# One score tile in three masked by VectorE instead of TensorE and ScalarE, in a fused attention kernel

## The chip, the cores and the metric

The kernel runs on one core of a Trainium2 chip. The metric is the device time of one launch in microseconds. In the profile PE is TensorE's matmul, PEld its weight load, DVE is VectorE, ACT is ScalarE, POOL is GpSimd, SP is the engine that issues most DMAs. PSUM is the memory that TensorE writes its products to; a bank holds 512 fp32 values on each of 128 partitions.

## What is computed

A sequence of 64 image tokens (from 16x16 patches, through two noisy linear layers and a projection) and 512 text tokens of width 128, for 16 batches. A layernorm, linear attention with a decay, a residual, a second layernorm and a second residual follow. (The last block of the reference looks for one-hot marks and adds to columns beyond the width of 128 only, so that what is left of it is adding the normalised value to the input.) The attention, cut to what matters:

```
qkv = x @ qkv_w.T + qkv_b
q = (elu(q) + 1) / sqrt(E);  k = elu(k) + 1
log_lambda_cum = clip(cumsum(log(0.9 + 0.1 * sigmoid(x @ decay_w.T + decay_b))), -50, 50)
k_decayed = k * exp(-log_lambda_cum);  q_decayed = q * exp(log_lambda_cum)
memory_state = cumsum(k_decayed (x) v)
num = q_decayed . memory_state
den = q_decayed . cumsum(k_decayed) + 1e-6
out = (num / den) @ out_w.T + out_b
out * rsqrt(mean(out * out) + 1e-8) * norm_scale
```

There are 8 heads of E = 16. q and k are positive, so every product q.k ("score") is positive too; within a chunk of 64 tokens only the scores of a key that is not later than the query may count.

## The kernel before

Two batches (a pair) are worked on side by side: tokens of one lie on partitions 0 to 63, tokens of the other on 64 to 127. A pair has 9 chunks of 64 tokens. A **tile** is one chunk of both batches (128 rows), a **group** is three tiles (j = 0, 1, 2), and there are 24 groups, three to a pair. The attention is done by chunks: a running state (`S`, keys times values so far) gives the part of earlier chunks, and 64x64 scores the part inside the chunk. The decay is folded into the values and the denominator (`vp`).

Every engine has its own program, written out by hand in a fixed order, and waits for the others by counting semaphores. The main loop runs over steps c = 0 to 23 (TensorE's over 0 to 22, with the last written out). Step c does the attention of group c, makes x^T, v, q and k of the next groups (n = c + 1, a = c + 2, b = c + 3), and finishes earlier ones (m = c - 1, e = c - 2, t = c - 3, f = c - 4).

What the text below calls by name:
- `scores(c, j)` (L346 to L373): TensorE multiplies k by q spread over the heads (L365; four products of 64x64 weights and 256 columns, fp32, each two instructions in the trace) into `bankVS`. Then it adds the mask: four bf16 products of the identity with `neg_b` (L370), which add -3e38 where the key is later than the query.
- `relu_scores(c, j)` (L638): ScalarE reads the two banks (128x512), sets what is negative to zero, and writes `A[j]`. `intra` (L410) multiplies `A[j]` by `vp`. All three tiles use the same PSUM space, so `scores` of a tile waits for the pass over the tile before (`s_A`, one count for each tile).
- `turn_x(a)` (L480, L487): transposes of the normalised input `xn`; they follow the scores of tile 1. `xn` is written by GpSimd (L1098).
- VectorE, in a step: `out_moments` and `out_spread` of group f, `gate(n)`, `copy_state(c, 0)`, `open_q(n)`, `copy_state(c, 1)`, `sums_before(n)` (L923: L927 or L929, then L933), `divide(m)` (L941: L944, L946; for which `open_sums(c)` waits on TensorE), `add_residual(t)` (L887: L894), `ahead_moments(b)` (L869: L818), `open_k(n)` (L911: L913), `clip(n)` (L936: L938, waits for TensorE's `cumulate(n)`), `ahead_spread(b)` (for which GpSimd's `xn` waits), `copy_state(c, 2)`, `weigh_v(n)`, `mean_square(e)`.
- ScalarE, from the end of a step to the next: `decay_k(n)` (L652: L654; waits for `clip(n)`), two squares of `square(e)` with their reads (L644), then `copy_ktok` of the next step (L656: L658; waits for TensorE's `turn_k`, L541), which writes `ktok` out of `bankX`. `make_q` (L504, L510) writes its product into the same bank and waits for `copy_ktok`.

TensorE's order in step c is `turn_k(c)`, `make_v(n)` (L500), `make_q(n)`, `add_state(c, 0)` (L443), `scores(c, 0)`, `intra(m, 1)`, `intra(m, 2)`, `add_state(c, 1)`, `scores(c, 1)`, `turn_x(a)`, `project(e)`, `make_k(n)`, `scores(c, 2)`, `open_sums(c)`, `intra(c, 0)`, `add_state(c, 2)`, `cumulate(n)`, `inter(c)`, `turn(m)`.

Of the kernel before, what the change touches and what calls it, by code (L numbers as in the profile page):

```python
# [9 lines left out]
ALU = mybir.AluOpType  # L10
ACT = mybir.ActivationFunctionType

P = 128
# [4 lines left out]
HB = H // 2  # L18
E = D // H
C = 64  # L20
TEXT = 512
CHUNKS = (C + TEXT) // C
TILES = 3
# [36 lines left out]
def build(nc, txt, patches, cst_in, wts_in, noisy_w, noisy_sw, cols_in, rows_in, eo_in, out):  # L60
    with ExitStack() as ctx:
        def sb(name, shape, dt=F32):
            return ctx.enter_context(nc.sbuf_tensor(name, shape, dt))
# [4 lines left out]
        def sem(name):  # L68
            return ctx.enter_context(nc.semaphore(name))
# [13 lines left out]
        cst_of = {n: cst[:, a:a + w] for n, (a, w) in CST.items()}  # L83
# [12 lines left out]
        ones_b = sb("ones_b", [P, P], BF16)  # L96
        ident_b = sb("ident_b", [P, P], BF16)
        neg_b = sb("neg_b", [P, C], BF16)
        part = [sb(f"part{i}", [P, D], BF16) for i in range(3)]
        rest = [sb(f"rest{i}", [P, D]) for i in range(2)]  # L100
        bias_o = sb("bias_o", [P, D], BF16)
# [5 lines left out]
        def ring(name, shape, dt=F32):  # L107
            return [sb(f"{name}{g}", shape, dt) for g in range(GROUPS)]

        h = [sb(f"h{i}", [P, TILES, D]) for i in range(H_RING)]  # L110
# [9 lines left out]
        k = ring("k", [P, GT])  # L120
        qbd = ring("qbd", [P, HB, GT])
# [9 lines left out]
        A = ring("A", [P, 2, HB, C])  # L131
# [27 lines left out]
        sc_ps = bankS[:, :, 0:HB * C]  # L159
# [38 lines left out]
        s_sc, s_A, s_nd, s_on, s_st, s_S, s_oTps, s_oT, s_ops, s_oc, s_osq = (  # L198
            sem(n) for n in ("scores_ready", "A_masked", "sums_ready", "norm_steps", "state_added", "state_copied",
                             "oT_product", "oT_copied", "o_product", "o_copied", "o_squared"))  # L200
# [100 lines left out]
        def _(pe):  # L301
# [44 lines left out]
            def scores(g, j):  # L346
                T = TILES * g + j
                r = g % GROUPS
                if T == 0:
                    pe.wait_ge(s_small, 1)  # L350
                    pe.wait_ge(s_qfirst, 1)
                    pe.wait_ge(s_mish, 3)
                if j == 0:
                    pe.wait_ge(s_k, g + 1)
                if T == 1 or (j == 0 and T > 0):
                    pe.wait_ge(s_qbd[r], 16 * HB * (g // GROUPS + 1))
                if T > 0:
                    pe.wait_ge(s_A, T)
                if j == 0 and g > 1:
                    pe.wait_ge(s_oT, g - 1)  # L360
                for hh in (0, 1):
                    ch = slice(C * hh, C * hh + C)
                    for half in (0, 1):
                        x0 = P * j + C * half
                        pe.matmul(sc_ps[C * half:C * half + C, hh, :], k[r][ch, x0:x0 + C], qbd[r][ch, :, x0:x0 + C],  # L365
                                  start=True, stop=False, skip_group_check=True)
                for hh in (0, 1):
                    ch = slice(C * hh, C * hh + C)
                    for half in (0, 1):
                        mm = pe.matmul(sc_ps[C * half:C * half + C, hh, :], ident_b[ch, ch],  # L370
                                       neg_b[ch, None, :].broadcast_to([C, HB, C]), start=False, stop=True,
                                       skip_group_check=True)
                mm.then_inc(s_sc, 1)  # L373
# [184 lines left out]
            for c in range(LAST):  # L558
                n, m, a, e = c + 1, c - 1, c + 2, c - 2
                ahead = a < N_GROUPS  # L560
# [48 lines left out]
        def _(act):  # L609
# [28 lines left out]
            def relu_scores(g, j):  # L638
                act.wait_ge(s_sc, TILES * g + j + 1)
                act.activation(A[j][:, :, :, :].rearrange("p b h l -> p b (h l)"), sc_ps, ACT.Relu).then_inc(s_A, 1)  # L640
# [6 lines left out]
            def copy_turned(g):  # L647
                act.wait_ge(s_oTps, g + 1)
                act.activation(oT[g % GROUPS][:, :].rearrange("p (j b l) -> p b j l", j=TILES, b=2),  # L649
                               oT_ps.rearrange("p b (j l) -> p b j l", j=TILES), ACT.Copy).then_inc(s_oT, 1)  # L650
# [56 lines left out]
            for c in STEPS:  # L707
                n, a, e = c + 1, c + 2, c - 2
                new, ahead = n < N_GROUPS, a < N_GROUPS
                if c == LAST:  # L710
                    copy_turned(e)
                if c > 0:
                    copy_ktok(c)
                if 0 <= e and c < LAST:
                    copy_turned(e)
                if new:
                    read_v(n)
                    exp_q(n)
                if c > 0:
                    relu_scores(c, 0)  # L720
                if new:
                    log_decay(n)
                relu_scores(c, 1)
                if ahead:
                    copy_x(a)
                if 0 <= e:
                    act.wait_ge(s_ops, e + 1)
                    square(e, o_ps, (0,))
                    copy_projected(e)
                if new:  # L730
                    exp_k(n)
                relu_scores(c, 2)
                if new:
                    decay_k(n)
                if 0 <= e:
                    act.wait_ge(s_oc, e + 1)
                    square(e, oc[e % GROUPS], (1, 2)).then_inc(s_osq, 1)
                if c == 1:
                    output_bias()
# [11 lines left out]
            for g in (NEXT_LAST, LAST):  # L751
                r = g % GROUPS
# [4 lines left out]
            for g in (NEXT_LAST, LAST):  # L757
                r = g % GROUPS
# [5 lines left out]
        def _(dve):  # L764
# [65 lines left out]
            def copy_state(g, j):  # L830
                T = TILES * g + j
                if T % CHUNKS == CHUNKS - 1:
                    return
                dve.wait_ge(s_st, state_copies(T) + 1)
                dve.tensor_tensor(S[(T + 1) % S_RING][:, :, :], st_ps,  # L835
                                  cst_of["blocks"][:, None, :].broadcast_to([P, 2, SB]), ALU.mult).then_inc(s_S, 1)
# [5 lines left out]
            def constants():  # L842
                dve.tensor_copy(ident_b[:, :], cst_of["ident"])
                dve.tensor_copy(neg_b[:, :], cst_of["neg"])
                dve.tensor_scalar(eps_i[:, :], cst_of["ident"], DEN_EPS, None, ALU.mult).then_inc(s_small, 1)

            def read_rows():
# [21 lines left out]
            def ahead_moments(a):  # L869
                dve.wait_ge(s_hload[a % H_RING], loaded(a))  # L870
                moments(stat[a % GROUPS], s_stat, h[a % H_RING])
# [39 lines left out]
            def open_k(g):  # L911
                dve.wait_ge(s_ke, g + 1)
                dve.scalar_tensor_tensor(k[g % GROUPS][:, :], ek[g % GROUPS][:, :], 1.0, xqk_ps, ALU.min,  # L913
                                         ALU.max).then_inc(s_k, 1)
# [8 lines left out]
            def sums_before(g):  # L923
# [7 lines left out]
                for j in range(1, TILES):  # L931
                    dve.wait_ge(s_before, 3 * g + j)
                    dve.tensor_tensor(before[r][:, j, :], before[r][:, j - 1, :], L[r][:, j - 1, :],  # L933
                                      ALU.add).then_inc(s_before, 1)

            def clip(g):  # L936
                dve.wait_ge(s_cum, g + 1)
                dve.tensor_scalar(cc[g % GROUPS][:, :, :], cum_ps.rearrange("p (t h) -> p t h", t=TILES), -50.0, 50.0,  # L938
                                  ALU.max, ALU.min).then_inc(s_clip, 1)
# [45 lines left out]
            for c in STEPS:  # L985
                n, m, b, e, t, f = c + 1, c - 1, c + 3, c - 2, c - 3, c - 4
                new, ahead = n < N_GROUPS, b < N_GROUPS
                if 0 <= f:
                    out_moments(f)
                    out_spread(f)  # L990
                if new:
                    gate(n)
                copy_state(c, 0)
                if new:
                    open_q(n)
                    copy_state(c, 1)
                if new:
                    sums_before(n)
                if 0 <= m:
                    divide(m)  # L1000
                if 0 <= t:
                    add_residual(t)
                if c == LAST:
                    copy_state(LAST, 1)
                if ahead:
                    ahead_moments(b)
                if c == 0:
                    p0, np_ = IMAGE[2]
                    image_out(2, himg[:, p0:p0 + np_, :])
                if new:  # L1010
                    open_k(n)
                    clip(n)
                if ahead:
                    ahead_spread(b)
                copy_state(c, 2)
                if new:
                    weigh_v(n)
                if c == LAST:
                    out_moments(LAST - 3)
                    out_spread(LAST - 3)  # L1020
                if 0 <= e:
                    mean_square(e)
                if c == 0:
                    split_output_bias()
# [15 lines left out]
            for g in (NEXT_LAST, LAST):  # L1040
                r = g % GROUPS
# [143 lines left out]
```

## Time and profile before

| | |
|---|---|
| median of three timed runs | 249.52 us (248.48 to 250.02) |
| the profiled execution | 248.24 us |
| its span | 246.3 us |
| busy: TensorE / VectorE / ScalarE / GpSimd | 93% / 75% / 66% / 67% |
| mean granted TensorE clock | 0.965 of full speed |

The span runs from the first to the last instruction of the profiled execution; the rest of its time lies around it. The rows below are of that execution. Their first number, in a timeline, is the start in microseconds from the beginning of the span.

### The profile page before, as it was taken

The numbers are of one execution on the slowest core, as the hardware profiler recorded it, in microseconds if no ns is written. First come the engines' busy times: TensorE is split into PE (matmuls) and PEld (weight loads), VectorE is DVE, ScalarE is ACT, GpSimd is POOL, SyncE is SP. The second block draws the span as 40 slices with busy tenths as digits, with TensorE's granted clock in tenths as the row PEclk, the third lists the DMA queues.
The fourth block names the chain that finished last, engine by engine and source line by source line (L and its number), as shares of the span: only waits on it lengthen the run. The fifth ranks groups of instructions, "written<-read, shape, count | busy, mean of one in ns | idle before, by whom it ended". The sixth has DMA issues, their size and how long they took to land.

```text
span 246.3 us, 13837 instructions
## 1 busy us (share of the span) xinstructions
PE 228.9 (93%) x5780; PEld 175.2 (71%) x5780; DVE 185.1 (75%) x845; ACT 163.8 (66%) x475; POOL 164.0 (67%) x308
## 2 busy tenths in 40 slices
PE   8789899999999999999999999999999999999720
PEld 8446576787878778787877878788787878877620
DVE  0688766668787878878797788878878787777581
ACT  2344567777677777777777777777777677776642
POOL 7014332255787797779779777977977797663464
PEclk9889999999999999999999999999999999999855
DMA  5901212111223223322331332232232212211114
GB/s 164 287 5 44 69 43 70 40 45 52 66 63 77 72 63 79 92 58 62 82 92 46 82 84 63 65 80 67 67 77 77 65 38 52 71 36 36 36 34 96
DMA packets 26306, 17.20 MB, mean 70 GB/s; under 512 B 3458, under 2 KB 25602, under 8 KB 26244
## 3 DMA queue, kind: packets, MB, share of 16 engines
q1 hardware_dynamic: 25540, 15.60, 23.4%
q8 instruction: 46, 0.75, 1.2%
q10 hardware_dynamic: 704, 0.72, 0.9%
q14 instruction: 16, 0.13, 0.2%
HBM read 6.47 MB, written 4.72 MB: 45 GB/s over the span
## 4 chain that ended last, share of the span: by engine, by line
PE 88%; POOL 3%; DVE 3%; DMA 2%; ACT 2%; issue 1%; POOLq 0%; SPq 0%; ACTq 0%
PE bankVS L365 14%; PE bankN L421 13%; PE bankX L510 7%; PE bankX L517 7%; PE bankVS L500 7%; PE bankVS L476 6%; PE bankST L443 5%; PE bankX L541 4%; PE bankX L487 4%; PE bankVS L458 4%; PE bankN L406 4%; PE bankVS L370 3%; DMA cols<-in_columns 2%; PE bankVS L473 2%; POOL rn L1069 1%
## 5 line engine op out<-in xcount | busy, mean ns | idle before, releaser
L640 ACT ACTIVATE A<-bankVS 128x512 f32<-128x512 f32 x72 | 43.0, 597 | 28.5 <-PE bankVS L370 25.6
L1087 POOL TENSOR_TENSOR rn<-ve,minus_half 128x3 f32<-128x3 f32 x24 | 22.6, 942 | 48.5 <-DVE ve L828 48.5
L365 PE MATMUL bankVS<-qbd,k 64*64 64x256 f32 x576 | 45.4, 385 | 0.4 <-ACT oT L649 0.4
L421 PE MATMUL bankN<-vp,A 64*64 64x17 f32 x2304 | 41.3, 206 | 1.1 <-issue 1.1
L421 PEld LDWEIGHTS bankN<-vp,A 64*64 64x64 f32 x2304 | 39.6, 135 | 3.1 <-issue 1.1
L835 DVE TENSOR_TENSOR S<-bankST,cst 128x136 f32<-128x136 f32 x64 | 18.7, 292 | 19.2 <-PE bankST L443 19.1
L1098 POOL TENSOR_SCALAR xn<-h,rn 128x128 f32<-128x128 f32 x69 | 30.4, 453 | 2.5 <-POOL rn L1089 0.2
L818 DVE BATCH_NORM_STATS2 stat<-h 128x6 f32<-128x128 f32 x141 | 31.4, 276 | 0.1
L1080 POOL TENSOR_SCALAR y<-h,sc,rn 128x128 f32<-128x128 f32 x59 | 29.8, 516 | 2.1
L1107 POOL TENSOR_TENSOR tt<-oc,scale 128x384 f32<-128x384 f32 x22 | 22.2, 1010 | 12.6 <-ACT oc L687 12.2
L1064 POOL TENSOR_TENSOR rr<-ms,minus_half 128x3 f32<-128x3 f32 x24 | 20.5, 852 | 8.6 <-DVE ms L880 8.6
L365 PEld LDWEIGHTS bankVS<-qbd,k 64*64 64x64 f32 x576 | 15.2, 132 | 13.3 <-issue 13.3
L443 PEld LDWEIGHTS bankST<-vp,ktok 64*64 64x64 f32 x512 | 13.5, 133 | 13.2 <-issue 12.5
L894 DVE SCALAR_TENSOR_TENSOR h<-tt,rr,h 128x128 f32<-128x128 f32 x72 | 22.5, 366 | 0.2 <-issue 0.2
L510 PE MATMUL bankX<-xT,wf 128*128 128x384 f32 x48 | 21.8, 535 | 0.7 <-DVE xT L964 0.7
L443 PE MATMUL bankST<-vp,ktok 64*64 64x68 f32 x512 | 21.6, 238 | 0.4 <-DVE S L835 0.4
L370 PE MATMUL bankVS<-neg_b,ident_b 64*64 64x256 bf16 x288 | 21.0, 269 | 0.0
L1069 POOL TENSOR_TENSOR rn<-ve,minus_half 128x3 f32<-128x3 f32 x24 | 20.4, 850 | 0.7 <-DVE ve L828 0.6
L500 PE MATMUL bankVS<-wf,xT 128*128 128x136 f32 x144 | 20.8, 280 | 0.0
L517 PE MATMUL bankX<-xT,wf 128*128 128x384 f32 x48 | 20.2, 502 | 0.6 <-ACT xT L681 0.6
L476 PE MATMUL bankVS<-wts,oT 128*128 128x128 f32 x138 | 19.1, 275 | 0.0
L500 PEld LDWEIGHTS bankVS<-wf,xT 128*128 128x128 f32 x144 | 18.4, 190 | 0.6 <-ACT xT L681 0.3
(133 smaller groups left out, 522.6 us busy)
## 6 DMA issues: line engine op xcount, KB each, us to landing
qbd<-q SPq DMA_DIRECT2D x92, 48.0 KB
result<-y SPq DMA_DIRECT2D x46, 96.0 KB, 2.3
h<-in_txt SPq DMA_DIRECT2D x32, 96.0 KB, 3.0
h<-in_txt SPq DMA_DIRECT2D x16, 64.0 KB, 2.5
pix<-in_patches SPq DMA_DIRECT2D x1, 512.0 KB, 6.4
h<-himg SPq DMA_DIRECT2D x7, 64.0 KB, 2.0
pix<-in_patches SPq DMA_DIRECT2D x1, 384.0 KB, 5.2
wts<-in_weights SPq DMA_DIRECT2D x1, 324.0 KB, 5.0
```

The source lines that it names most:

```text
L365: pe.matmul(sc_ps[C * half:C * half + C, hh, :], k[r][ch, x0:x0 + C], qbd[r][ch, :, x0:x0 + C], start=True, stop=False, skip_group_check=True)
L370: mm = pe.matmul(sc_ps[C * half:C * half + C, hh, :], ident_b[ch, ch], neg_b[ch, None, :].broadcast_to([C, HB, C]), start=False, stop=True ...
L421: mm = pe.matmul(nd_ps[rows_of(half, hh), half, c0:c0 + W1E], A[j][tok, hh, h4, :], vp[r][tok, j, HB * hh + h4, :], start=False, stop=(j = ...
L443: mm = pe.matmul(st_ps[C * hh:C * hh + C, half, :], ktok[r][tok, j, C * hh:C * hh + C], vp[r][tok, j, HB * hh:HB * hh + HB, :], start=(T % ...
L476: mm = pe.matmul(dst[:, j, :], oT[g % GROUPS][:, P * j:P * j + P], w_of["o"], start=False, stop=True, skip_group_check=True)
L500: mm = pe.matmul(v_ps[:, j, :], xT[g % GROUPS][:, P * j:P * j + P], wf_of["vd"], start=True, stop=True, skip_group_check=True)
L510: pe.matmul(xqk_ps, wf_of["q"], xT[g % GROUPS][:, :], start=True, stop=True).then_inc(s_qps, 1)
L517: pe.matmul(xqk_ps, wf_of["k"], xT[g % GROUPS][:, :], start=True, stop=True).then_inc(s_kps, 1)
L640: act.activation(A[j][:, :, :, :].rearrange("p b h l -> p b (h l)"), sc_ps, ACT.Relu).then_inc(s_A, 1)
L818: ins = dve.bn_stats(stat[:, j, :], src[:, j, :])
L1080: ins = pool.tensor_scalar(y[r][:, j, :], h2[r][:, j, :], sc2[r][:, j:j + 1], rn2[r][:, 1, j:j + 1], ALU.mult, ALU.add)
L1098: ins = pool.tensor_scalar(xn[ar][:, j, :], h[a % H_RING][:, j, :], rn[ar][:, 0, j:j + 1], rn[ar][:, 1, j:j + 1], ALU.mult, ALU.add)
```

## The change

Tile 1 of each group loses its mask products: the four score products are then the end of what TensorE does for the tile. ScalarE's pass over tile 1 is gone. In its place VectorE makes one pass (`mask_scores`) over the same 128x512 values: the maximum with zero, times a causal matrix of ones and zeros (`causal`, 128x256, used for both banks), into `A[1]`. It stands after `copy_state(c, 1)`. `causal` is written once among the constants. And on VectorE `ahead_moments(b)` moves from before `open_k(n)` to behind it. Tiles 0 and 2 stay as they are.

```diff
@@ -362,9 +363,9 @@
-                        pe.matmul(sc_ps[C * half:C * half + C, hh, :], k[r][ch, x0:x0 + C], qbd[r][ch, :, x0:x0 + C],
-                                  start=True, stop=False, skip_group_check=True)
-                for hh in (0, 1):
+                        mm = pe.matmul(sc_ps[C * half:C * half + C, hh, :], k[r][ch, x0:x0 + C], qbd[r][ch, :, x0:x0 + C],
+                                       start=True, stop=(j == 1), skip_group_check=True)
+                for hh in (0, 1) if j != 1 else ():
@@ -720,7 +721,6 @@
                 if new:
                     log_decay(n)
-                relu_scores(c, 1)
                 if ahead:
                     copy_x(a)
@@ -842,6 +842,8 @@
             def constants():
                 dve.tensor_copy(ident_b[:, :], cst_of["ident"])
                 dve.tensor_copy(neg_b[:, :], cst_of["neg"])
+                dve.tensor_copy(causal[:, :].rearrange("p (h l) -> p h l", h=HB),
+                                cst_of["U"][:, None, :].broadcast_to([P, HB, C]))
@@ -932,6 +934,13 @@
+            def mask_scores(g):
+
+                dve.wait_ge(s_sc, TILES * g + 2)
+                dve.scalar_tensor_tensor(A[1][:, :, :, :].rearrange("p b h l -> p b (h l)"), sc_ps, 0.0,
+                                         causal[:, None, :].broadcast_to([P, 2, HB * C]), ALU.max,
+                                         ALU.mult).then_inc(s_A, 1)
@@ -994,6 +1003,7 @@
                     copy_state(c, 1)
+                mask_scores(c)
                 if new:
                     sums_before(n)
@@ -1002,13 +1012,14 @@
-                if ahead:
-                    ahead_moments(b)
...
                 if new:
                     open_k(n)
+                if ahead:
+                    ahead_moments(b)
+                if new:
                     clip(n)
```

VectorE in a step of the main loop, from the second state copy to the spread, before:

```order
L835 TENSOR_TENSOR S<-bankST,cst 128x136
L927 MEMSET before 128x8
L933 TENSOR_TENSOR before<-before,L 128x8 x2
L944 RECIPROCAL rden<-bankN 128x24
L946 TENSOR_TENSOR on<-bankN,rden 128x384
L894 SCALAR_TENSOR_TENSOR h<-tt,rr,h 128x128 x3
L818 BN_STATS stat<-h 128x6 x3
L913 SCALAR_TENSOR_TENSOR k<-ek,bankX 128x384
L938 TENSOR_SCALAR cc<-bankVS 128x24
L824 BN_AGGR mv<-stat 128x2 x3
```

and the same place now:

```order
L835 TENSOR_TENSOR S<-bankST,cst 128x136
L941 SCALAR_TENSOR_TENSOR A<-bankVS,causal 128x512
L929 MEMSET before 128x8
L935 TENSOR_TENSOR before<-before,L 128x8 x2
L953 RECIPROCAL rden<-bankN 128x24
L955 TENSOR_TENSOR on<-bankN,rden 128x384
L896 SCALAR_TENSOR_TENSOR h<-tt,rr,h 128x128 x3
L915 SCALAR_TENSOR_TENSOR k<-ek,bankX 128x384
L818 BN_STATS stat<-h 128x6 x3
L947 TENSOR_SCALAR cc<-bankVS 128x24
L824 BN_AGGR mv<-stat 128x2 x3
```

The new pass stands ahead of six pieces of work, and k's pass and the moments have changed places.

ScalarE from q's exponential to decay_k and the copy of ktok, before:

```order
L663 ACTIVATE eq<-bankX,minus_one 128x384
L640 ACTIVATE A<-bankVS 128x512
L676 ACTIVATE L<-er,base 128x24
L640 ACTIVATE A<-bankVS 128x512
L681 ACTIVATE xT<-bankX 128x384
L644 ACTIVATE sq,ss<-bankVS 128x128
L687 ACTIVATE oc<-bankVS 128x384
L667 ACTIVATE ek<-bankX,minus_one 128x384
L640 ACTIVATE A<-bankVS 128x512
L654 ACTIVATE vp<-cc 128x24
L644 ACTIVATE sq,ss<-oc 128x128 x2
L658 ACTIVATE ktok<-bankX 128x384
```

and now:

```order
L664 ACTIVATE eq<-bankX,minus_one 128x384
L641 ACTIVATE A<-bankVS 128x512
L677 ACTIVATE L<-er,base 128x24
L682 ACTIVATE xT<-bankX 128x384
L645 ACTIVATE sq,ss<-bankVS 128x128
L688 ACTIVATE oc<-bankVS 128x384
L668 ACTIVATE ek<-bankX,minus_one 128x384
L641 ACTIVATE A<-bankVS 128x512
L655 ACTIVATE vp<-cc 128x24
L645 ACTIVATE sq,ss<-oc 128x128 x2
L659 ACTIVATE ktok<-bankX 128x384
```

The second of the three passes into `A` is gone; the copy of xT follows the logarithm directly. On TensorE the only difference in a step is that the four products L370 behind the second L365 are not there.

## Rows read from the trace of the kernel before

**Rows 1.** The page's chain that ended last: share of the span by engine, by line

```profile
PE 88%; POOL 3%; DVE 3%; DMA 2%; ACT 2%; issue 1%; POOLq 0%; SPq 0%; ACTq 0%
PE bankVS L365 14%; PE bankN L421 13%; PE bankX L510 7%; PE bankX L517 7%; PE bankVS L500 7%; PE bankVS L476 6%; PE bankST L443 5%; PE bankX L541 4%; PE bankX L487 4%; PE bankVS L458 4%; PE bankN L406 4%; PE bankVS L370 3%; DMA cols<-in_columns 2%; PE bankVS L473 2%; POOL rn L1069 1%
```

**Rows 2.** The page's groups: busy us, mean ns of one | idle before, releaser

```profile
L640 ACT ACTIVATE A<-bankVS 128x512 f32<-128x512 f32 x72 | 43.0, 597 | 28.5 <-PE bankVS L370 25.6
```

**Rows 3.** TensorE's timeline in steps 12 to 15: start us, length us, engine, line

```profile
131.47 0.61 PE L365 MATMUL bankVS<-qbd,k 64*64 64x256 f32 x8
131.90 0.29 PE L370 MATMUL bankVS<-neg_b,ident_b 64*64 64x256 bf16 x4
132.12 0.55 PE L487 MATMUL bankX<-cst,xn 128*128 128x128 f32 x3
...
134.10 0.66 PE L365 MATMUL bankVS<-qbd,k 64*64 64x256 f32 x8
...
137.45 0.91 PE L510 MATMUL bankX<-xT,wf 128*128 128x384 f32 x2
...
138.90 0.29 PE L370 MATMUL bankVS<-neg_b,ident_b 64*64 64x256 bf16 x4
139.01 1.07 PE L421 MATMUL bankN<-vp,A 64*64 64x17 f32 x64
...
140.06 0.61 PE L365 MATMUL bankVS<-qbd,k 64*64 64x256 f32 x8
...
146.16 0.91 PE L510 MATMUL bankX<-xT,wf 128*128 128x384 f32 x2
...
148.77 0.61 PE L365 MATMUL bankVS<-qbd,k 64*64 64x256 f32 x8
...
154.80 0.59 PE L510 MATMUL bankX<-xT,wf 128*128 128x384 f32 x1
```

**Rows 4.** VectorE's groups by shape: the passes over 128x512 out of PSUM

```profile
L807 DVE SCALAR_TENSOR_TENSOR u<-bankST,bias,gm 128x512 f32<-128x512 f32 x1 | 0.7, 743 | 0.0
...
L813 DVE TENSOR_TENSOR himg<-bankVS,pos_b 128x512 f32<-128x512 f32 x1 | 0.7, 691 | 0.7 <-PE bankVS L321 0.7
```

**Rows 5.** VectorE's timeline in steps 12 to 14 (in brackets: idle before)

```profile
131.93 0.16 DVE L929 TENSOR_TENSOR before<-before,L 128x8 f32<-128x8 f32 x1
...
132.41 0.30 DVE L944 RECIPROCAL rden<-bankN 128x24 f32<-128x24 f32 x1
...
133.22 0.91 DVE L894 SCALAR_TENSOR_TENSOR h<-tt,rr,h 128x128 f32<-128x128 f32 x3
134.05 0.67 DVE L818 BATCH_NORM_STATS2 stat<-h 128x6 f32<-128x128 f32 x3
134.82 0.55 DVE L913 SCALAR_TENSOR_TENSOR k<-ek,bankX 128x384 f32<-128x384 f32 x1
135.81 0.18 DVE L938 TENSOR_SCALAR cc<-bankVS 128x24 f32<-128x24 f32 x1 [0.43 <-PE bankVS L534]
...
141.81 0.94 DVE L894 SCALAR_TENSOR_TENSOR h<-tt,rr,h 128x128 f32<-128x128 f32 x3
...
149.26 0.07 DVE L927 MEMSET before<- 128x8 f32 x1
...
149.66 0.30 DVE L944 RECIPROCAL rden<-bankN 128x24 f32<-128x24 f32 x1
...
150.47 1.05 DVE L894 SCALAR_TENSOR_TENSOR h<-tt,rr,h 128x128 f32<-128x128 f32 x3
```

**Rows 6.** ScalarE's timeline at the turn from step 12 to 13

```profile
136.03 0.24 ACT L654 ACTIVATE vp<-cc 128x24 f32<-128x24 f32 x1 [0.52 <-DVE cc L938]
...
136.65 0.19 ACT L644 ACTIVATION_READ_ACCUMULATOR sq<-oc 128x1 f32 x1
136.91 0.49 ACT L658 ACTIVATE ktok<-bankX 128x384 f32<-128x384 f32 x1
```

**Rows 7.** GpSimd's timeline: the normalised input that step 12 transposes

```profile
129.31 1.31 POOL L1098 TENSOR_SCALAR xn<-h,rn 128x128 f32<-128x128 f32 x3
```

More of the change, by code:

```diff
@@ L98, in build @@
         neg_b = sb("neg_b", [P, C], BF16)
+        causal = sb("causal", [P, HB * C])
         part = [sb(f"part{i}", [P, D], BF16) for i in range(3)]
```

## The prediction

> **What bounds the kernel now.** I read the chain of work that ended last first, then the timelines of three neighbouring steps of the main loop (12, 13 and 14). The chain runs through TensorE for 88% of the span, and the mask product (L370) has 3% of the span in it, for all three tiles of a group together [rows 1]. So time taken off TensorE is time off the end, as long as nothing that TensorE waits for comes later. ScalarE is the opposite case: its 72 passes over the scores (L640) were preceded by 28.5 us of waiting [rows 2], so a third of them taken away is by itself worth nothing.
>
> **What TensorE gives back.** At tile 1 of step 12 the score products start at 131.47, the mask products at 131.90, and the transposes of xn at 132.12 [rows 3]. Where the same four mask products are followed by other 64x64 products (138.90, then 139.01) they take 0.11 us [rows 3]. So of the 0.22 us ahead of the transposes 0.11 is the products and 0.11 the change from 64x64 to 128x128 products, which stays, now behind the scores themselves. I count 0.11 us for each of the 23 loop steps, 2.5 us in all. The chain agrees: 3% of 246.3 is 7.4 us for 72 tiles, 0.10 us each [rows 1]. In the last step TensorE soon waits for others; I count nothing there.
>
> The Trainium skill's page "TensorEngine Tiling (Array Packing)", section "Key Properties", says that a change of tiling mode drains TensorE. The 0.11 us before the transposes agrees with such a drain, and by that rule it is paid after the scores as well as after the mask.
>
> **What VectorE takes on.** One pass per group over 128x512, out of PSUM, with a second input from SBUF. The nearest rows are the passes of that size: 0.69 us (himg) and 0.74 us (u) [rows 4]. I take 0.70, and 0.62 until the next one may start, since neighbouring passes of VectorE overlap by 0.08 us (the residual at 133.22 is 0.91 long, and the next pass starts at 134.05) [rows 5]. ScalarE did the same in 0.60 [rows 2]. Ahead of it there is a new wait for the scores of tile 1: they start at 131.47 and end 0.61 later [rows 3]; with some 0.04 us of signalling (the distance from the end of cc at 135.99 to decay_k at 136.03 [rows 5, 6]) the pass starts at 132.12, where sums_before (L929) started at 131.93 [rows 5]. Queued behind it on VectorE are sums_before, divide, the residual, open_k, the moments, clip, the spread, the last state copy and weigh_v.
>
> **Who waits for that queue.** Its results, one by one, for step 12:
> - divide: open_sums waits for it, behind the scores of tile 2, which start at 134.10 [rows 3]. Divide ended about 133.3 and now ends at 132.12 + 0.62 + 0.48 + 0.81 + 0.08 = 134.11; open_sums comes more than 0.4 us after 134.10, since those scores take as long as at tile 1. Free, with 0.4 us to spare.
> - The scores of tile 2 also wait for the new pass itself, which ends at 132.82, 1.2 us ahead of them. Free.
> - k: turn_k, the last thing that waits for it, comes after 136. Because the moments moved behind it, k starts right after the residual: 132.12 + 0.62 + 0.48 + 0.81 + 0.83 = 134.86, against 134.82 now [rows 5]. Free.
> - clip: it releases ScalarE's decay_k, behind which are queued two squares with their reads and then copy_ktok, and make_q (L510) waits for copy_ktok. This is the place with little slack. decay_k started at 136.03, the last read at 136.65, and copy_ktok at 136.91, 0.49 long; make_q started at 137.45, 0.05 after its end [rows 3, 6]. ScalarE could have started copy_ktok 0.09 us into that last read, at 136.74 (0.71 us after decay_k), so the slack was 0.17 us.
> - The spread: GpSimd's xn waits for it. It ended at 130.62, 1.5 us ahead of the transposes at 132.12 [rows 3, 7]; it gets later by 0.1 to 0.3. Free.
>
> **The step by that path.** From the start of the scores of tile 1 to the start of the next make_q, through VectorE and ScalarE: 0.61 + 0.04 to the new pass, 0.62 for it, 0.48 sums (131.93 to 132.41), 0.81 divide (132.41 to 133.22), R residual, 0.47 k (0.55 less the overlap), 0.59 moments (0.67 less the overlap), 0.18 + 0.04 clip to decay_k, 0.71 to copy_ktok, 0.49 + 0.05 to make_q [rows 5, 6]. That is 5.09 + R. R is the residual's time less the overlap, and it differs: 0.83, 0.86 and 0.97 in steps 12, 13 and 14 (0.91, 0.94, 1.05 long); in step 14 the sums begin with a memset and take 0.40 (149.26 to 149.66) [rows 5].
> - Step 12: 5.09 + 0.83 = 5.92. Today it is 137.45 - 131.47 = 5.98; with 0.11 less, 5.87 is wanted. VectorE's path is 0.05 too long; gain 0.06.
> - Step 13: 5.95. Today 146.16 - 140.06 = 6.10, wanted 5.99. Gain 0.11.
> - Step 14: 5.01 + 0.97 = 5.98. Today 154.80 - 148.77 = 6.03, wanted 5.92. Gain 0.05 [rows 3].
>
> Three steps give 0.22 us instead of 0.33. The pattern goes by the group's place among the three of its pair, so it comes six times in steps 3 to 20: 1.3 us. Steps 0 to 2 have no residual on VectorE and steps 21 and 22 no moments, so their path is 0.6 to 0.9 us shorter and each gives the full 0.11: 0.55 us. Against it stands one more constant, a 128x256 copy ahead of the first q pass. Its price lies between 0 (VectorE waits for others in that stretch) and the 0.69 us of a pass of twice its size [rows 4], once; I take 0.1, nearer to hidden.
>
> **The sum.** -1.3 - 0.55 + 0.1 = about -1.8 us. The span of 246.3 becomes 244.5. The profiled execution took 248.24, 1.9 us more than its span, so it would take 246.4. The three timed runs have a median of 249.52, 1.3 above the profiled one; against the median the forecast is 247.7.
>
> **The rivals.**
> 1. VectorE's path never decides. The whole excess is 0.05 in steps 12 and 14, and the residual, now 0.91 to 1.05 long, moves 0.8 us against GpSimd's work and may come out shorter. Then all 23 x 0.11 = 2.5 us come: 247.0.
> 2. Nothing is left. Either the change to 128x128 products costs 0.11 more behind the four-byte scores than behind the bf16 mask products (no row shows the former with so many columns), or the new pass and the moments each hold VectorE 0.05 us longer. The path then equals today's. Time as now: 249.5. For it speaks that the slack is so small, against it that each term has its row.
> 3. Slower: VectorE becomes the bound, by the path from the tile-1 scores through the new pass to clip, copy_ktok and make_q. Each 0.01 us more on it costs 0.18 over steps 3 to 20. With the new pass at 0.74 (+0.05), the moments at 0.70 until clip starts (+0.11), and the residual at 0.97 in every step (+0.14, +0.11, 0; +0.08 on average), it is 0.24 longer, 4.3 us in all: 252.0. It beats the gain from 0.10 us on. Against it: it wants all the upper ends at once.
>
> The Trainium skill's page "SBUF — State Buffer", section "SBUF: two separate sides", has a rule that speaks for rival 3: a VectorE pass with two SBUF inputs and a GpSimd instruction that reads SBUF exclude each other for a whole instruction. By it the new pass, with one input there, is exempt, while the residual, with two, is moved against GpSimd's work. So far the rows show it 0.91 to 1.05 us long, so what the lock did to it differs by 0.14 us between steps [rows 5].
>
> That the change doesn't do what it says is ruled out by the order of the instructions: four products and a ScalarE pass fewer, a VectorE pass more, in each step.
>
> **How the numbers follow.** The forecast (part of TensorE's gain comes through) has a chance of 0.50, with a range of its own of 246.9 to 248.7. Rival 1 has 0.20, rival 2 0.18, rival 3 0.12. The range of 246.6 to 251.0 leaves out most of rival 3 and a little at the lower end. A measurement of this kernel can tell about 1% (2.5 us) from no change: faster by more takes half of rival 1 and the lower tail of the forecast, 0.20; slower by more is most of rival 3, 0.10; within it 0.70.
>
> **What the profile after would show.** 192 mask products. At tile 1 the transposes start 0.54 us behind the scores, not 0.65. The new pass takes 0.69 to 0.74 us and starts 0.04 after the scores' end. The wait of 0.43 us ahead of clip (135.81) [rows 5] is gone in steps 3 to 20. In steps like 12 and 14 copy_ktok comes right behind the squares, no longer right behind turn_k, and make_q 0.05 after it. From tile-1 scores to tile-1 scores steps 12 and 13 take 8.53 and 8.60 us, where they took 8.59 and 8.71 [rows 3]. The forecast is wrong if a pass between the new one and clip is longer than its row, or if clip isn't what decides make_q.

## The result, and the profile after

| | before | after |
|---|---|---|
| median of the timed runs | 249.0 us | 254.06 us |
| profiled execution / its span | 248.24 / 246.3 us | 253.76 / 252.0 us |
| ratio | | 1.024 (95% interval 1.019 to 1.030) |
| busy: TensorE / VectorE / ScalarE / GpSimd | 93 / 75 / 66 / 67% | 91 / 82 / 59 / 64% |

The change makes the kernel 2.4% slower. The forecast was 0.7% faster, and 254.06 lies above its range. The mean granted TensorE clock was higher in the profiled execution after (0.984 against 0.965), so the clock is not what made it slower.

The page's chain that ended last, of the kernel after, says at once that the bound has moved:

```profile
PE 52%; DVE 29%; ACT 7%; issue 4%; POOL 4%; DMA 2%; POOLq 0%; SPq 0%
DVE h L896 11%; PE bankVS L366 10%; PE bankN L422 10%; PE bankX L511 8%; PE bankST L444 4%; DVE A L941 4%; DVE stat L818 4%; ACT sq L645 3%; PE bankVS L501 3%; PE bankX L518 3%; DVE k L915 3%; DVE before L935 2%; ACT ktok L659 2%; DMA cols<-in_columns 2%; PE bankVS L477 2%
```

TensorE had 88% of it [rows 1] and has 52%. The largest single item is not the new pass (A, L941, 4%) but the residual (h, L896, 11%), an instruction that the change doesn't touch. Its group and that of GpSimd's tt pass:

```profile
L896 DVE SCALAR_TENSOR_TENSOR h<-tt,rr,h 128x128 f32<-128x128 f32 x72 | 33.4, 516 | 0.2 <-issue 0.2
...
L1118 POOL TENSOR_TENSOR tt<-oc,scale 128x384 f32<-128x384 f32 x22 | 22.7, 1031 | 9.9 <-ACT oc L688 9.9
...
L941 DVE SCALAR_TENSOR_TENSOR A<-bankVS,causal 128x512 f32<-128x512 f32 x24 | 16.6, 692 | 3.2 <-PE bankVS L366 0.2
```

The 72 residual passes took 22.5 us before (366 ns each) and take 33.4. The mean hides that it is two kinds of step. VectorE's timeline in two neighbouring steps of the kernel after (start, length), the residual three passes at a time:

```profile
135.58 0.69 DVE L941 SCALAR_TENSOR_TENSOR A<-bankVS,causal 128x512 f32<-128x512 f32 x1
...
137.47 0.91 DVE L896 SCALAR_TENSOR_TENSOR h<-tt,rr,h 128x128 f32<-128x128 f32 x3
138.30 0.54 DVE L915 SCALAR_TENSOR_TENSOR k<-ek,bankX 128x384 f32<-128x384 f32 x1
138.77 0.67 DVE L818 BATCH_NORM_STATS2 stat<-h 128x6 f32<-128x128 f32 x3
...
144.06 0.69 DVE L941 SCALAR_TENSOR_TENSOR A<-bankVS,causal 128x512 f32<-128x512 f32 x1
...
145.96 1.72 DVE L896 SCALAR_TENSOR_TENSOR h<-tt,rr,h 128x128 f32<-128x128 f32 x3
147.59 0.54 DVE L915 SCALAR_TENSOR_TENSOR k<-ek,bankX 128x384 f32<-128x384 f32 x1
...
148.65 0.16 DVE L947 TENSOR_SCALAR cc<-bankVS 128x24 f32<-128x24 f32 x1
```

GpSimd's in the same steps:

```profile
136.74 1.50 POOL L1091 TENSOR_SCALAR y<-h,sc,rn 128x128 f32<-128x128 f32 x3
138.21 1.03 POOL L1118 TENSOR_TENSOR tt<-oc,scale 128x384 f32<-128x384 f32 x1
...
144.93 1.33 POOL L1091 TENSOR_SCALAR y<-h,sc,rn 128x128 f32<-128x128 f32 x3
146.23 1.03 POOL L1118 TENSOR_TENSOR tt<-oc,scale 128x384 f32<-128x384 f32 x1
```

In the first step the residual is nearly over when tt starts at 138.21, and is 0.91 us long. In the second tt starts 0.27 us into it and ends at 147.26; the residual takes 1.72. The view of that line in the window 145.9 to 147.7 (shortest / median / longest pass in ns, first and last start) shows where:

```profile
L896 DVE SCALAR_TENSOR_TENSOR h<-tt,rr,h x3: 341/440/1089, 146.0 to 147.3; 128x128 f32<-128x128 f32 x3
```

The view gives shortest, median and longest, not their order. In time, the three passes are 0.44, 1.09 and 0.34 us long. The second starts at 146.32, 0.09 us into tt, and ends at 147.41, 0.15 after tt's end; the third is as short as ever. So a residual pass stood for as long as tt ran. This is no accident of one step: 15 of the 72 residual passes of this run are 1.00 to 1.11 us long, each started while tt ran, and each ended 0.15 us after tt's end. While the tt pass of the first step ran from 138.21, k's pass and the moments (one input from SBUF each) took 0.54 and 0.67, as ever.

What it does to TensorE, in its timeline after:

```profile
134.90 0.61 PE L366 MATMUL bankVS<-qbd,k 64*64 64x256 f32 x8
135.44 0.55 PE L488 MATMUL bankX<-cst,xn 128*128 128x128 f32 x3
...
140.78 0.91 PE L511 MATMUL bankX<-xT,wf 128*128 128x384 f32 x2
...
143.38 0.61 PE L366 MATMUL bankVS<-qbd,k 64*64 64x256 f32 x8
...
148.24 0.55 PE L542 MATMUL bankX<-cst,k 128*128 128x128 f32 x3
149.06 0.93 PE L501 MATMUL bankVS<-wf,xT 128*128 128x136 f32 x6 [0.28 <-DVE cc L947]
150.07 0.91 PE L511 MATMUL bankX<-xT,wf 128*128 128x384 f32 x2
...
152.68 0.61 PE L366 MATMUL bankVS<-qbd,k 64*64 64x256 f32 x8
```

From tile-1 scores to tile-1 scores the step with a short residual takes 8.48 us, the one with a long residual 9.30 (before: 8.59 and 8.71 [rows 3]). From the fourth step that has a residual on, steps go short, long, long; what lets every third step escape was not tested. One thing stands in these rows that the path in the prediction did not name: clip releases make_v (L501, the wait of 0.28) as well as decay_k. ScalarE tells the rest:

```profile
148.84 0.24 ACT L655 ACTIVATE vp<-cc 128x24 f32<-128x24 f32 x1 [1.53 <-DVE cc L947]
...
149.46 0.19 ACT L645 ACTIVATION_READ_ACCUMULATOR sq<-oc 128x1 f32 x1
149.55 0.47 ACT L659 ACTIVATE ktok<-bankX 128x384 f32<-128x384 f32 x1
```

copy_ktok comes right behind the squares, ends at 150.02, and make_q starts at 150.07: the path that was walked in the prediction, with a residual twice as long.

### The profile page after: what moved, and what is told of

Same layout as the page of the kernel before. It is cut to its first block, busy times and chain, and to the rows that moved or that the text cites. A ratio compares the mean times of both kernels' runs of the same rounds, so it can differ in the third digit from the quotient of the medians.

```text
span 252.0 us, 13646 instructions
## 1 busy us (share of the span) xinstructions
PE 229.2 (91%) x5684; PEld 170.8 (68%) x5684; DVE 206.4 (82%) x870; ACT 149.2 (59%) x451; POOL 162.1 (64%) x308
## 4 chain that ended last, share of the span: by engine, by line
PE 52%; DVE 29%; ACT 7%; issue 4%; POOL 4%; DMA 2%; POOLq 0%; SPq 0%
DVE h L896 11%; PE bankVS L366 10%; PE bankN L422 10%; PE bankX L511 8%; PE bankST L444 4%; DVE A L941 4%; DVE stat L818 4%; ACT sq L645 3%; PE bankVS L501 3%; PE bankX L518 3%; DVE k L915 3%; DVE before L935 2%; ACT ktok L659 2%; DMA cols<-in_columns 2%; PE bankVS L477 2%
## 5 line engine op out<-in xcount | busy, mean ns | idle before, releaser
L641 ACT ACTIVATE A<-bankVS 128x512 f32<-128x512 f32 x48 | 28.7, 598 | 9.1 <-PE bankVS L371 6.1
L896 DVE SCALAR_TENSOR_TENSOR h<-tt,rr,h 128x128 f32<-128x128 f32 x72 | 33.4, 516 | 0.2 <-issue 0.2
L835 DVE TENSOR_TENSOR S<-bankST,cst 128x136 f32<-128x136 f32 x64 | 17.9, 279 | 15.9 <-PE bankST L444 15.8
L1091 POOL TENSOR_SCALAR y<-h,sc,rn 128x128 f32<-128x128 f32 x59 | 27.2, 474 | 2.1
L682 ACT ACTIVATE xT<-bankX 128x384 f32<-128x384 f32 x23 | 11.3, 491 | 26.6 <-PE bankX L488 26.6
L501 PE MATMUL bankVS<-wf,xT 128*128 128x136 f32 x144 | 21.7, 287 | 4.0 <-DVE cc L947 4.0
L501 PEld LDWEIGHTS bankVS<-wf,xT 128*128 128x128 f32 x144 | 18.4, 190 | 7.3 <-issue 6.7
L655 ACT ACTIVATE vp<-cc 128x24 f32<-128x24 f32 x24 | 5.9, 244 | 28.4 <-DVE cc L947 28.4
```

Of the source, the lines that this page charges most:

```text
L501: mm = pe.matmul(v_ps[:, j, :], xT[g % GROUPS][:, P * j:P * j + P], wf_of["vd"], start=True, stop=True, skip_group_check=True)
L896: ins = dve.scalar_tensor_tensor(h2[r][:, j, :], tt[r][:, j, :], rr[r][:, j:j + 1], h[g % H_RING][:, j, :], ALU.mult, ALU.add)
L1091: ins = pool.tensor_scalar(y[r][:, j, :], h2[r][:, j, :], sc2[r][:, j:j + 1], rn2[r][:, 1, j:j + 1], ALU.mult, ALU.add)
```

## The experiments

Two theories stand against each other. **Lock**: a residual pass (two inputs from SBUF) is shut out while GpSimd's tt (also two inputs) runs, and the new pass pushed the residual onto tt. **Path**: VectorE's queue is simply longer by the new pass, or the new order of k and moments costs; the residual's length follows from something else. Each run's ratio is to runs of the kernel before on the same chip, whose median was 246.5 to 248.4.

### A delay alone, on the kernel before

```diff
...
                 dve.wait_ge(s_st, state_copies(T) + 1)
+                for i in range(4 if j == 1 and 0 < g < LAST else 0):
+                    dve.tensor_tensor(spare[i][:, :, :], st_ps,
+                                      cst_of["blocks"][:, None, :].broadcast_to([P, 2, SB]), ALU.mult)
...
(and open_k ahead of ahead_moments, as in the change)
```

> The kernel before, with its masks and its ScalarE pass, and two edits: k's pass ahead of the moments as in the change, and in steps 1 to 22 four idle copies of the state (into spare tiles) ahead of the second state copy, which hold VectorE 0.84 us there, about what the new pass and its wait held it. No computation differs. Lock theory (the residual on VectorE, with two inputs from SBUF, is shut out while GpSimd's tt pass runs, once it is late enough to meet it): the residual grows from 0.9-1.05 to 1.6-1.75 us in at least one step in three, and the time goes to 252-257. Rival (VectorE's path is simply longer by the new pass, and the residual's length is its own matter): the residual stays at 0.9-1.05, the path is 5.95 against 5.98 now, and the time stays at 249-250.

Measured: ratio 1.038 (1.033 to 1.044), 257.98 us. VectorE and GpSimd in one step:

```profile
138.77 1.76 DVE L898 SCALAR_TENSOR_TENSOR h<-tt,rr,h 128x128 f32<-128x128 f32 x3
```

```profile
139.34 1.03 POOL L1112 TENSOR_TENSOR tt<-oc,scale 128x384 f32<-128x384 f32 x1
```

Nothing of the mask was touched, and the residual is as slow as in the change. So neither the new pass itself nor the missing mask products make it slow; being late does. The median came out 1 us above the lock theory's range. In this run's main loop two residuals are long (1.76 and 1.75 us) whose counterparts in the change are short, and a step with a short residual takes 8.59 us, as before, since TensorE has its mask products here.

### GpSimd reads nothing in the place of tt

```diff
-                pool.tensor_tensor(tt[r][:, :, :], oc[r][:, :, :], scale[:, None, :].broadcast_to([P, TILES, D]),
-                                   ALU.mult).then_inc(s_t, 1)
+                pool.memset(tt[r][:, :, :], 0.5).then_inc(s_t, 1)
```

> The changed kernel, with GpSimd's tt pass (projected output times scale, 128x384, two inputs from SBUF) replaced by a fill of the same tile with a constant, so that it reads nothing; the output's scale factor is left out of the computation with it. Lock theory: no residual is over 1.1 us, the steps take 8.5 to 8.6 us and the time is 247-248.5, as was forecast for the change. Rival (the residual is slow for another reason, such as the place in which it now stands or the new pass ahead of it): residuals of 1.7 us stay and the time stays at 253-255.

Measured: ratio 0.989 (0.983 to 0.994), 245.84 us. VectorE and GpSimd:

```profile
143.55 0.96 DVE L896 SCALAR_TENSOR_TENSOR h<-tt,rr,h 128x128 f32<-128x128 f32 x3
```

```profile
143.79 0.41 POOL L1118 MEMSET tt<- 128x384 f32 x1
```

The fill starts 0.24 us into the residual, where tt would, and the residual is 0.96 us long; the longest single pass of the run is 0.49, as in the kernel before. The whole loss is gone and the gain is there. The fill writes the same tile as tt did, so it isn't the writing that holds the residual. But the fill is also shorter (0.41 against 1.03), so this run alone doesn't separate reading from lasting.

### GpSimd reads one tensor in place of two

```diff
...
+                pool.tensor_scalar(tt[r][:, :, :], oc[r][:, :, :], 1.0, None, ALU.mult).then_inc(s_t, 1)
```

> The changed kernel with GpSimd's tt pass reading one tensor (times 1.0) in place of two; the output's scale factor is left out of the computation. If the residual is shut out by any GpSimd pass that reads SBUF for as long as it runs: residuals as long as the rest of that pass, 1.2-1.75 us, and 252-255. If it takes two inputs on GpSimd's side too: residuals of 0.9-1.1 us and 246-248.

Measured: ratio 0.999 (0.996 to 1.003), 247.13 us. VectorE and GpSimd:

```profile
143.30 1.21 DVE L896 SCALAR_TENSOR_TENSOR h<-tt,rr,h 128x128 f32<-128x128 f32 x3
```

```profile
143.58 1.20 POOL L1118 TENSOR_SCALAR tt<-oc 128x384 f32<-128x384 f32 x1
```

This pass is even longer than tt (1.20 against 1.03) and meets the residual at the same point (0.28 us in), but the residual is 1.21 us, not 1.72, and its longest pass is 0.62, not 1.11. The single passes of this run show what is different. A residual pass that starts 0.03 to 0.15 us into this GpSimd pass ends 0.65 to 0.67 us after the GpSimd pass started, however late it started itself. So it waits here too, but it is let go 0.53 us before the GpSimd pass ends; behind tt it ended 0.15 us after it. Both expectations were half right: the price is between the two, in length and in time.

The y passes (128x128, one input and two scalars for each row) are no milder than tt, only shorter. In the kernel after, 11 residual passes of 0.44 to 0.45 us started while a y pass of 0.45 us ran, and each ended 0.13 to 0.14 us after its end. The 0.49 us passes of the kernel before are of the same kind.

### tt in three passes

```diff
...
+                for j in range(TILES):
+                    ins = pool.tensor_tensor(tt[r][:, j, :], oc[r][:, j, :], scale[:, :], ALU.mult)
+                ins.then_inc(s_t, 1)
```

> The changed kernel with GpSimd's tt pass cut into three of 128x128, same values. Lock theory: a residual pass waits at most for a third of tt (some 0.35 us), and the three of each take turns: residuals of 1.2-1.5 us in place of 1.7, the time 248-253. Rival (the residual waits for tt as a whole, as for a semaphore): unchanged, 254.

Measured: ratio 1.013 (1.009 to 1.017), 250.65 us. VectorE and GpSimd:

```profile
146.01 1.37 DVE L896 SCALAR_TENSOR_TENSOR h<-tt,rr,h 128x128 f32<-128x128 f32 x3
```

```profile
146.29 1.41 POOL L1119 TENSOR_TENSOR tt<-oc,scale 128x128 f32<-128x128 f32 x3
```

The residuals take 0.91 and 1.37 us, and the longest pass is 0.57. The GpSimd passes are about 0.5 us each here, and the residual passes of 0.55 us end 0.15 us after one of them. Same values, half of the loss against the kernel before gone: what is waited for is the rest of one GpSimd instruction.

### The residual out of tt's way

After clip, and, as a second version, after weigh_v, with the change otherwise as it is:

```diff
-                if 0 <= t:
+                if c == LAST:
                     add_residual(t)
...
                 if new:
                     clip(n)
+                if 0 <= t and c < LAST:
+                    add_residual(t)
```

> The changed kernel with add_residual moved from behind divide to right behind clip (not in the last step). Lock theory: clip, and with it ktok and make_q, no longer waits for the residual, so all 0.11 us of a step come through: 246.5-247.5, if GpSimd's chain (it starts from the spread, which now comes 0.85 us later) stays clear of it; should the residual meet tt behind clip too, it is long again but off the path to make_q, and the time is 247-250. Rival (path theory without a lock): the same place, 246.5-247.5, with residuals of 0.9-1.05 us throughout.

> The changed kernel with add_residual moved behind weigh_v, the last large VectorE pass of a step (not in the last step). The spread comes earlier than in the change and GpSimd's chain with it; the residual meets GpSimd's short passes and xn, not tt. Lock theory: residuals of 0.85-1.1 us, clip on time, the time 246.5-247.5, 2 to 3 us below the kernel before. Rival (the 0.11 us of the mask products isn't TensorE's to give back, or another result of VectorE decides): 249 or more.

Measured: 0.990 (0.985 to 0.994), 245.74 us, and 0.991 (0.987 to 0.994), 245.69 us. VectorE in the first, then in the second:

```profile
141.55 0.56 DVE L915 SCALAR_TENSOR_TENSOR k<-ek,bankX 128x384 f32<-128x384 f32 x1 [0.57 <-ACT ek L668]
...
142.61 0.17 DVE L947 TENSOR_SCALAR cc<-bankVS 128x24 f32<-128x24 f32 x1
142.69 0.87 DVE L896 SCALAR_TENSOR_TENSOR h<-tt,rr,h 128x128 f32<-128x128 f32 x3
```

```profile
144.31 0.86 DVE L896 SCALAR_TENSOR_TENSOR h<-tt,rr,h 128x128 f32<-128x128 f32 x3
```

In the first, GpSimd's tt started at 141.69 and took 1.00: the residual starts as it ends. In other steps of that run a residual pass starts 0.24 to 0.30 us before tt's end; it takes 0.38 to 0.45 us and again ends 0.15 us after tt. VectorE now waits 0.57 us for ScalarE ahead of k's pass, so its queue doesn't decide in this step, and the chain is TensorE's again, as the page of the second version says (84%, against 52% after and 88% before):

```profile
PE 84%; DVE 6%; POOL 4%; DMA 2%; issue 1%; ACT 1%; POOLq 0%; SPq 0%
```

Both beat the kernel before by 1% and the change by 3.3% and 3.2% (0.990 and 0.991 over 1.024).

### What the parts are worth by themselves

TensorE's side alone (mask products of tile 1 left out of the kernel before, nothing put in their place):

```diff
...
+                for hh in (0, 1) if j != 1 else ():
```

> The kernel before with the four mask products of tile 1 left out and nothing else changed; ScalarE's pass stays and VectorE gets nothing. The causal mask of tile 1 is left out of the computation. It is TensorE's side of the change alone. If my 0.11 us for each step is right: 2.3 to 2.7 us faster, 245.8-246.3. Rival (the change from 64x64 to 128x128 products costs more behind the fp32 scores, or the step is held by something else): less than 1 us.

Measured: 0.990 (0.987 to 0.994), 2.4 us of 247. TensorE's timeline, tile-1 scores and the transposes:

```profile
132.53 0.61 PE L365 MATMUL bankVS<-qbd,k 64*64 64x256 f32 x8
133.07 0.55 PE L487 MATMUL bankX<-cst,xn 128*128 128x128 f32 x3
```

0.54 us apart where it was 0.65 [rows 3]. The 0.11 us a step is real, it is paid once and no more, and the two moved versions above get as much as this run does (0.990 and 0.991), within the intervals.

The move alone, on the kernel before:

```diff
-                if 0 <= t:
+                if c == LAST:
                     add_residual(t)
...
                 if new:
                     weigh_v(n)
+                if 0 <= t and c < LAST:
+                    add_residual(t)
```

> The kernel before with add_residual moved behind weigh_v (not in the last step), masks and moments as they were. If the gain of the two moved versions of the change is TensorE's 0.11 us a step, the move alone is worth nothing here, since the residual wasn't on the path to make_q: within 0.7 us of the kernel before. Rival (the move itself is the gain, because GpSimd's chain or ktok comes earlier by it): 2 to 3 us faster.

Measured: 1.003 (0.999 to 1.007). The move is worth nothing where the residual isn't on the path and doesn't meet tt.

The order of k and moments:

```diff
+                if ahead:
+                    ahead_moments(b)
...
                 if new:
                     open_k(n)
-                if ahead:
-                    ahead_moments(b)
```

> The changed kernel with the moments put back ahead of k's pass, where they stood before; the mask pass stays on VectorE. The residual meets tt all the same, and clip comes at the same time, since k and moments together are as long either way; but k comes 0.6 us later. Lock theory: residuals of 1.7 us in two of three steps; turn_k then waits for k as well, and the time is 254-258, not below the change. Rival (the new order is what costs): 250 or less.

Measured: 1.049 (1.043 to 1.056), 259.14 us, a longest residual pass of 1.11 us as in the change; the range ended 1 us too low. TensorE does wait for k ahead of turn_k, but that isn't what costs. TensorE, then ScalarE, in one step:

```profile
133.33 0.55 PE L542 MATMUL bankX<-cst,k 128*128 128x128 f32 x3 [0.53 <-DVE k L915]
133.72 0.86 PE L501 MATMUL bankVS<-wf,xT 128*128 128x136 f32 x6
134.64 0.59 PE L511 MATMUL bankX<-xT,wf 128*128 128x384 f32 x1
```

```profile
134.02 0.19 ACT L645 ACTIVATION_READ_ACCUMULATOR sq<-oc 128x1 f32 x1
134.12 0.47 ACT L659 ACTIVATE ktok<-bankX 128x384 f32<-128x384 f32 x1
```

turn_k is over at 133.88, copy_ktok starts at 134.12, behind the squares, and make_q 0.05 us after its end: it is the path through clip that decides, as in the change. What is worse here is the number of meetings. The residual is long (1.61 to 1.75 us) in every step of the loop, not in two of three, and every step takes about 9.30 us, as the long ones of the change do. Six steps more at 0.8 us are 5 us, and the spans of the two profiled executions are 257.1 and 252.0 us. Why the old order makes the residual meet tt in every step stays open.

### A second tile on VectorE

On top of the version with the residual behind weigh_v: tile 0 as well (its pass ahead of open_q), or tile 2 as well (its pass behind open_k).

> The version with the residual behind weigh_v, and tile 0 treated like tile 1: no mask products, no ScalarE pass, VectorE's pass ahead of open_q (not for the first tile of all). VectorE stood idle 0.7 us ahead of the second state copy, which the pass can fill. If it fits, TensorE gives back another 0.11 us a step: 243-244.5. If VectorE becomes the bound (about 8.0 us of work in a step of 8.5, and q, for which the transposes of xn wait, 0.6 us later): 246-250.

> The version with the residual behind weigh_v, and tile 2 treated like tile 1, its pass between k's pass and the moments. The pass puts 0.61 us on the path to clip, decay_k, ktok and make_q: 5.70 by the rows of the kernel before, against 5.81 to 5.99 wanted. It should just fit: 243-245. If not, each 0.01 us more costs 0.23: 245-250.

Measured: 1.037 (1.029 to 1.045) and 1.054 (1.047 to 1.060), 256.26 and 260.27 us. Both lie above the worst that was allowed for, 250 us. In neither does the work fit. In the first, VectorE runs its whole step almost without a wait:

```profile
134.21 0.68 DVE L940 SCALAR_TENSOR_TENSOR A<-bankVS,causal 128x512 f32<-128x512 f32 x1
...
138.23 0.56 DVE L914 SCALAR_TENSOR_TENSOR k<-ek,bankX 128x384 f32<-128x384 f32 x1 [0.45 <-ACT ek L669]
...
143.29 0.68 DVE L940 SCALAR_TENSOR_TENSOR A<-bankVS,causal 128x512 f32<-128x512 f32 x1
```

One step is 9.08 us, with one wait of 0.45 in it that its timeline names. TensorE waits for the pass over tile 0 before it can start the scores of tile 1:

```profile
134.94 0.66 PE L367 MATMUL bankVS<-qbd,k 64*64 64x256 f32 x8 [0.23 <-DVE A L940]
```

So the scores of tile 1 come late, and what follows them down to ek as well, for which VectorE then waits. The chain has VectorE at 46% and TensorE at 33%. The residual is 0.87 us in these steps, away from tt, so this is the path theory's kind of loss, which the change itself didn't have.

For tile 2 the residual is 0.86 to 0.88 us in all steps of the loop too, but one. VectorE's k pass waits for ek, and the new pass and the moments stand between it and clip:

```profile
140.64 0.55 DVE L915 SCALAR_TENSOR_TENSOR k<-ek,bankX 128x384 f32<-128x384 f32 x1 [0.57 <-ACT ek L669]
141.11 0.68 DVE L941 SCALAR_TENSOR_TENSOR A<-bankVS,causal 128x512 f32<-128x512 f32 x1
141.71 0.67 DVE L818 BATCH_NORM_STATS2 stat<-h 128x6 f32<-128x128 f32 x3
142.30 0.17 DVE L947 TENSOR_SCALAR cc<-bankVS 128x24 f32<-128x24 f32 x1
```

ScalarE's copy_ktok follows its squares (143.21 to 143.68) and make_q starts at 143.73, 0.05 us later. So here the path through clip decides again, this time because of the second mask pass on it, and steps take 9.20, 9.20 and 8.98 us.

## Why the prediction was wrong

Point by point, by its own steps:

- **What TensorE gives back, 0.11 us a step**: right. 0.54 us behind the scores, 2.4 us in all by the run that leaves the products out. The Trainium skill's page "TensorEngine Tiling (Array Packing)", section "Key Properties", says that a change of tiling mode drains TensorE. The rows agree: the 0.11 us is paid behind the scores instead.
- **The new pass**: 0.69 us in 24 passes, start 0.07 us behind the end of the scores (135.58 against 134.90 + 0.61); 0.70 and 0.04 were forecast.
- **The path**, 5.09 + R from tile-1 scores to make_q: right. With the measured residual, less 0.08, it gives 5.92 and 6.73; the rows after give 140.78 - 134.90 = 5.88 and 150.07 - 143.38 = 6.69. That make_v waits for clip too was not seen. It costs nothing of its own: make_v starts at 149.06, and in the step before make_q followed make_v's start by 0.76 us (140.02 to 140.78), which would be 149.82 here, ahead of the 150.07 that copy_ktok allows.
- **R, the residual's length**: this is the step that failed. The prediction took 0.83, 0.86 and 0.97 from the rows of before [rows 5] and let the residual start 0.8 us later with the same length. Measured: 0.83, 1.64, 1.65. It named the move against GpSimd's work and even the lock, but sized it by "0.14 us between steps", the difference between residuals that all ran beside the y passes. None of those rows had the residual beside tt. By the walk the residual would start at 134.03, 142.62 and 151.25 in steps 12, 13 and 14; GpSimd's timeline of before has tt starting at 134.41, 142.95 and 151.66 there, 1.0 us long. Laying the shifted interval of 0.9 us and more against the other engine's rows would have shown meetings in all three. Two of three came; in step 12 GpSimd's own passes had moved later too, and tt started within the last residual pass, which holds nothing up. The bound for a pass that is shut out is the length of what it meets, 1.0 us, not the spread of passes that met something else.
- **Rival 3** was right in its path and in its sign and had 0.12. Its price, 0.24 us a step, was made of small upper ends; the real one is 0.8 us in two steps of three.
- **The sum with R as measured**: three steps take 27.06 us (mask pass at 126.30 to 153.36), against 25.94 before (turn_k at 127.73 to 153.67): +1.1, six times 6.7. Less the 0.55 that the prediction has for the other five steps that is 6.2; the span grew by 5.7.
- k, divide, xn and the tile-2 scores were free, as forecast. The exchange of k and moments was counted as free, and on the path it is: with the old order the path is as long. It matters in another way, since with the old order the residual meets tt in every step.

The Trainium skill's "SBUF — State Buffer", "SBUF: two separate sides", says that a VectorE pass with two SBUF inputs and any GpSimd instruction that reads SBUF exclude each other for the whole instruction. The trace agrees for tt: 1.09 us for a pass of 0.34, with its end 0.15 us behind tt's. It agrees for the y passes, behind whose end the stretched residual passes end by 0.13 to 0.14 us; they cost little because they are 0.45 us long. It agrees for the fill, which reads nothing and held no residual pass up. It differs for one instruction: the single-input pass of 1.20 us over 128x384 let the residual go 0.53 us before its own end, so that no pass was over 0.62. There the measurement decides.

## What to carry to other kernels

When an edit shifts an instruction on one engine, lay its new interval against the rows of the engine that may exclude it, and price a meeting at the length of what it meets; a length read in the old place holds only for the old neighbours. A pass that is handed from a waiting engine to a fuller one is paid in that engine's order, so look which entry in its queue is neither awaited soon nor safe where it lands, and move that one first: here one moved call turned 2.4% slower into 1% faster.

## What the runs showed of the hardware

- A VectorE pass of 0.34 us with two SBUF inputs that starts while GpSimd's tt runs (128x384, two inputs, 1.03 us) ends 0.15 us after tt's end: it took 0.38 to 0.45 us where 0.24 to 0.30 of tt were left, and 1.00 to 1.11 where nearly all of it was.
- Behind a GpSimd pass over 128x128 with one input and two scalars (y, 0.45 us) such a pass, where it is held up, ends 0.13 to 0.14 us after it, and takes up to 0.49. Beside a fill of 128x384 it kept its 0.34 us.
- Behind a GpSimd pass over 128x384 with one input and a constant factor (1.20 us) it ends 0.65 to 0.67 us after that pass's start, 0.53 before its end, and takes up to 0.62.
- GpSimd pays too: y passes that met residual passes took up to 0.70 us in the kernel before, where they take 0.45 to 0.51 alone, and tt took up to 1.11 us in the kernel after where it met the residual, 1.00 alone.
- VectorE passes with one SBUF input (k's with PSUM as the other, the moments) ran beside tt at their usual length (0.54 and 0.67 us).
- Cutting the GpSimd instruction in three shortened the longest residual pass from 1.11 to 0.57 us.
- The change from 64x64 to 128x128 products costs the same 0.11 us behind fp32 products (the transposes start 0.54 us behind the start of the scores, the 64x64 mask products 0.43) and behind the bf16 mask products (0.22 where 64x64 products follow after 0.11).
